# A selective scan's state-0 products on ScalarE, and its carried state added to the input's first column

### What does this kernel compute?

```python
dA = jnp.exp(jnp.einsum('bld,dn->bldn', dt, A))
dBu = jnp.einsum('bld,bln->bldn', dt * xc, Bm)

def step(hst, inp):
    dA_t, dBu_t, C_t = inp
    hst = dA_t * hst + dBu_t
    return (hst, jnp.einsum('bdn,bn->bd', hst, C_t))
...
y = ys.transpose(1, 0, 2) + xc * D
y = y * jax.nn.silu(z)
```

### What does the change do?

1. **State 0.** The four products of state 0 (k = 0 and 16) leave DVE (`mac_dve`, L659) and go to ACT (`init_act`), two ahead of one exp and one ahead of each of the next two, in slots 1 and 17. PE's wait for a free `ht` bank and DVE's first accumulation look to the new event.
2. **The carried state.** In a second half the scans start from 0.0. Instead, POOL multiplies the carried states of a group by the first column of dA (`carried_log`, `carried_state`, with an exp on ACT, `carried_act`; once per group), and after each v product adds 128x3 values to the first column of the three tiles. v is announced after that add.
3. **Places.** New `ORDER`, `LAGS`, spread states (1, 2, 6, 11, 13 where they were 1, 6, 9, 11, 13), `SPREAD_LAG` 5 where it was 3 (POOL's add of a spread chunk comes two slots later), and `BURST_QUOTA` 8 where it was 3 (how many dense DVE parts may follow the second scan of a slot with an ACT burst). The portions of PE are written as 4, 8 and 12 twelfths and are the same thirds as before.

```diff
-SPREAD_LAG = 3
+SPREAD_LAG = 5
-BURST_QUOTA = 3
-SPREAD_MASK = 10818
+BURST_QUOTA = 8
+SPREAD_MASK = 10310
...
-ORDER = ("Y3 Y4 Y5 pad:3:0:3 DT3 pad:5:0:10 DT4 GN0 pad:5:19:6 O0 O1 DT5 O2 MU0 M1.0 pad:1:0:0 "
+ORDER = ("pad:3:1:0 Y3 Y4 Y5 pad:5:0:14 DT3 GN0 pad:5:19:6 O0 DT4 O1 DT5 O2 MU0 M1.0 pad:1:7:5 "
...
@@ scan_pool
-            e_v.inc_by(eng.tensor_tensor(
-                vv[:, k % 2, :, :], wu[:, G3 * g:G3 * g + G3, :],
-                bb[:, k % NBB:k % NBB + 1, :].to_broadcast([P, G3, T]), ALU.mult))
+            js = slice(G3 * g, G3 * g + G3)
+            product = eng.tensor_tensor(
+                vv[:, k % 2, :, :], wu[:, js, :],
+                bb[:, k % NBB:k % NBB + 1, :].to_broadcast([P, G3, T]), ALU.mult)
+            if not u.half:
+                e_v.inc_by(product)
+                return
+            e_vp.inc_by(product)
+            if k == 0:
+                carried_state(eng, u, 0)
+            eng.wait_ge(s_h0, u.b * NG + g + 1)
+            eng.wait_ge(e_vp.sem, u.b * SLOTS + k + 1)
+            first = vv[:, k % 2, :, 0]
+            e_v.inc_by(eng.tensor_tensor(first, first, hl[:, n, js], ALU.add))
+
+        def carried_log(eng, u, g):
+            js = slice(G3 * g, G3 * g + G3)
+            e_dt.wait(eng, u, G3 * g + G3 - 1)
+            eng.tensor_tensor(h0[:, :, :], a_neg[:, js, :],
+                              dt[:, js, 0:1].to_broadcast([P, G3, NS]), ALU.mult).then_inc(s_h0m, 1)
+
+        def carried_state(eng, u, g):
+            js = slice(G3 * g, G3 * g + G3)
+            eng.wait_ge(s_hl, u.b * SLOTS + NS * (g + 1))
+            eng.wait_ge(s_h0e, u.b * NG + g + 1)
+            part = hl[:, :, js]
+            eng.tensor_tensor(part, part, h0[:, :, :].rearrange("p j n -> p n j"),
+                              ALU.mult).then_inc(s_h0, 1)
+
+        def carried_act(eng, u, g):
+            eng.wait_ge(s_h0m, u.b * NG + g + 1)
+            eng.activation(h0[:, :, :], h0[:, :, :], ACT.Exp).then_inc(s_h0e, 1)
...
@@ scan_dve
-            start = hl[:, n, j:j + 1] if u.half else 0.0
...
-                start, ALU.mult, ALU.add))
+                0.0, ALU.mult, ALU.add))
...
+        def init_act(eng, u, k, c):
+            g, n = scan_of(k)
+            if c == 0:
                 e_cc.wait(eng, u)
                 e_yt.wait(eng, u, G3 * g + G3 - 1, back=1)
...
             e_ht.wait(eng, u, CH * k + c)
+            e_in.inc_by(eng.activation(y_part(g, c), ht[c % NHT][:, 0:G3 * P], ACT.Copy,
+                                       scale=ct[:, u.half, c, n:n + 1]))
...
@@ step, the queue of ACT
+                        if (k - 1) % NS == 0 and t >= G3 * k + NDA:
+                            for c in ((0, 1), (2,), (3,))[t - G3 * k - NDA]:
+                                init_act(eng, scan, k - 1, c)
```

More of the change, by code:

```diff
@@ L48 @@
 DVE_QUOTA = 1
+PE_A = 4
+PE_B = 8
 ZB = 3
@@ L77 @@
 DENSE_SLOTS = 31
-SPREAD_LAG = 3
+SPREAD_LAG = 5
 def scan_of(k):
     return k // NS, k % NS
-BURST_QUOTA = 3
-SPREAD_MASK = 10818
+BURST_QUOTA = 8
+SPREAD_MASK = 10310
 def spread(k, c):
     return c == CH - 1 and SPREAD_MASK >> k % NS & 1 == 1
-MACS = [(k, c) for k in range(SLOTS) for c in range(CH) if not spread(k, c)]
+INITS = [(k, c) for k in range(0, SLOTS, NS) for c in range(CH)]
+MACS = [(k, c) for k in range(SLOTS) for c in range(CH) if k % NS and not spread(k, c)]
 SPREADS = [(k, c) for k in range(SLOTS) for c in range(CH) if spread(k, c)]
@@ L389, in layer0 @@
         hl = sb("hl", [P, NS, KD])
+        h0 = sb("h0", [P, G3, NS])
         yy = sb("yy", [P, CH, DI])
@@ L649, in mac_dve @@
             g, n = scan_of(k)
-            if n == 0 and c == 0:
+            earlier = max(m for m in INITS + MACS if m < (k, c) and m[1] == c)
+            if earlier in INITS:
+                e_in.wait(eng, u, INITS.index(earlier))
+            else:
+                e_mac.wait(eng, u, MACS.index(earlier))
+            e_ht.wait(eng, u, CH * k + c)
+            y = y_part(g, c)
+            e_mac.inc_by(eng.scalar_tensor_tensor(
+                out=y, in0=ht[c % NHT][:, 0:G3 * P], scalar=ct[:, u.half, c, n:n + 1], in1=y,
+                op0=ALU.mult, op1=ALU.add))
+        def init_act(eng, u, k, c):
+            g, n = scan_of(k)
+            if c == 0:
                 e_cc.wait(eng, u)
                 e_yt.wait(eng, u, G3 * g + G3 - 1, back=1)
-            if n:
-                e_mac.wait(eng, u, MACS.index(max(m for m in MACS if m < (k, c) and m[1] == c)))
             e_ht.wait(eng, u, CH * k + c)
-            y = y_part(g, c)
-            scale = ct[:, u.half, c, n:n + 1]
-            if n == 0:
-                ins = eng.tensor_scalar(y, ht[c % NHT][:, 0:G3 * P], scale, None, ALU.mult)
-            else:
-                ins = eng.scalar_tensor_tensor(out=y, in0=ht[c % NHT][:, 0:G3 * P], scalar=scale,
-                                               in1=y, op0=ALU.mult, op1=ALU.add)
-            e_mac.inc_by(ins)
+            e_in.inc_by(eng.activation(y_part(g, c), ht[c % NHT][:, 0:G3 * P], ACT.Copy,
+                                       scale=ct[:, u.half, c, n:n + 1]))
         def scan_pe(eng, u, k, c):
@@ L667, in scan_pe @@
             back, last = (0, (at // CH, at % CH)) if at >= 0 else (1, (SLOTS - 1, CH + at))
-            if spread(*last):
+            if last in INITS:
+                e_in.wait(eng, u, INITS.index(last), back=back)
+            elif spread(*last):
                 e_sc.wait(eng, u, SPREADS.index(last), back=back)
@@ L1433, in step @@
                 if name == "pool" and live:
+                    if scan.half and k == 0:
+                        carried_log(eng, scan, 0)
                     scan_pool(eng, scan, k)
+                    if scan.half and k == NS - 4:
+                        carried_log(eng, scan, 1)
+                    if scan.half and k == NS - 2:
+                        carried_state(eng, scan, 1)
                 if name == "pool" and scan and 0 <= k - SPREAD_LAG < SLOTS \
@@ L1443, in step @@
                             scan_act(eng, scan, t)
+                        if scan.half and t == NDA - 1:
+                            carried_act(eng, scan, 0)
                     if not scan.half:
@@ L1452, in step @@
                             scan_pe(eng, scan, k, 1)
-                        dense_pe((k + (third + 1) / 3) * per)
+                        dense_pe((k + (PE_A, PE_B, 12)[third] / 12) * per)
                     if live and k == SLOTS - 1:
@@ L1466, in step @@
                             for c in macs_after(i, k in bursts):
-                                if k >= 1 and not spread(k - 1, c):
+                                if k >= 1 and (k - 1, c) in MACS:
                                     mac_dve(eng, scan, k - 1, c)
```

17 lines of the change are left out of this document (11 added, 6 removed), and 20 rows, old and new, of tables (LAGS, ORDER).

### Where does the old version spend its time?

The page is one execution under the profiler, slowest core; times in us unless marked ns, Lnnn a source line. Parts: engine busy times, 40 slices in busy tenths (PEclk is TensorE's granted clock), DMA queues, the critical chain, the costliest instruction groups (busy, mean ns, idle before and its releaser), DMA issues. The chain is left out here.

```text
span 4198.2 us, 48613 instructions
## 1 busy us (share of the span) xinstructions
PE 3836.2 (91%) x15575; PEld 2300.2 (55%) x15575; DVE 3485.8 (83%) x4627; ACT 2588.7 (62%) x4102; POOL 2585.2 (62%) x1314
## 2 busy tenths in 40 slices
PE   6679898989998989989898989899979979999999
PEld 4344545455444544544544455445544468888887
DVE  5899999999999999999999999999999155555555
ACT  4667676767677776767676767676755233343433
POOL 3778787777878787878787878778876120000000
PEclk8779999999999999999999999999989989999999
DMA  5122222222222222222222222222222511111110
GB/s 179 43 70 66 89 67 85 73 83 78 84 68 88 69 89 88 70 92 66 88 66 89 67 85 80 82 72 88 64 83 74 202 56 53 40 40 40 40 40 36
DMA packets 147748, 317.90 MB, mean 76 GB/s; under 512 B 15388, under 2 KB 15772, under 8 KB 147012
## 3 DMA queue, kind: packets, MB, share of 16 engines
q1 hardware_dynamic: 139936, 281.74, 20.7%
q0 software_dynamic: 6832, 28.99, 1.9%
q10 hardware_dynamic: 756, 4.44, 0.3%
HBM read 289.36 MB, written 25.76 MB: 75 GB/s over the span
## 5 line engine op out<-in xcount | busy, mean ns | idle before, releaser
L575 POOL TENSOR_TENSOR vv<-big,bb 128x1536 f32<-128x1536 f32 x512 | 1767.4, 3453 | 595.1 <-DVE hh L615 579.8
L586 ACT ACTIVATE bank<-big,a_neg 128x512 f32<-128x512 f32 x1536 | 1045.3, 689 | 795.4 <-DVE hh L615 791.2
L675 PEld LDWEIGHTS bank<-ident,hh 128*128 128x128 f32 x6144 | 758.6, 146 | 1092.1 <-DVE yy L661 508.1
L675 PE MATMUL bank<-ident,hh 128*128 128x128 f32 x6144 | 1026.6, 289 | 258.0 <-DVE yy L661 161.9
L661 DVE SCALAR_TENSOR_TENSOR yy<-bank,ct,yy 128x384 f32<-128x384 f32 x1760 | 1036.1, 601 | 135.5 <-PE bank L675 131.8
L615 DVE TENSOR_TENSOR_SCAN hh<-bank,hl,vv 128x512 f32<-128x512 f32 x768 | 972.2, 1273 | 25.5 <-ACT bank L586 14.5
L615 DVE TENSOR_TENSOR_SCAN hh<-bank,vv 128x512 f32<-128x512 f32 x768 | 926.3, 1214 | 37.5 <-POOL vv L575 19.1
L795 PE MATMUL bank<-tt,wring 128*128 128x512 f32 x1152 | 556.4, 596 | 17.1 <-ACT tt L781 16.3
L826 PE MATMUL bank<-hid,wring 128*128 128x512 f32 x1152 | 553.0, 596 | 1.8 <-DVE xr L842 1.8
L1745 POOL DMA_DIRECT2D out<-xb x16 | 12.2, 765 | 777.3 <-DVE xb L1740 777.3
L1696 ACT ACTIVATE big<-bank,vv 128x512 f32<-128x512 f32 x180 | 123.9, 688 | 366.7 <-PE bank L1601 366.7
(11 more groups left out here) (179 smaller groups left out, 5027.1 us busy)
## 6 DMA issues: line engine op xcount, KB each, us to landing
bb<-b_rows SPq DMA_DIRECT2D x512, 256.0 KB, 3.3
wring<-in_w_m SPq DMA_DIRECT2D x192, 384.0 KB, 3.1
xn<-in_x SPq DMA_DIRECT2D x16, 768.0 KB, 4.7
xr<-in_x SPq DMA_DIRECT2D x16, 768.0 KB, 6.1
x_scratch<-xr SPq DMA_DIRECT2D x16, 768.0 KB, 5.1
xb<-x_scratch SPq DMA_DIRECT2D x16, 768.0 KB, 4.5
out<-xb POOLq DMA_DIRECT2D x16, 768.0 KB, 4.0
big<-in_x SPq DMA_DIRECT2D x14, 768.0 KB, 5.5
```

The lines of the kernel that those rows point to most:

```text
L575: e_v.inc_by(eng.tensor_tensor(vv[:, k % 2, :, :], wu[:, G3 * g:G3 * g + G3, :], bb[:, k % NBB:k % NBB + 1, :].to_broadcast([P, G3, T]), A ...
L586: e_da.inc_by(eng.activation(da[t % NDA][:, :], dt[:, j, :], ACT.Exp, scale=a_neg[:, j, n:n + 1]))
L675: ins = eng.transpose(ht[c % NHT][:, i * P:(i + 1) * P], hh[:, k % 2, i, c * P:(c + 1) * P], ident[:, :])
```

### How fast was the old version?

| | us |
|---|---|
| median of three runs | 4197.73 |
| profiled execution | 4199.85 |
| its span in the trace | 4198.2 |
| preparation, to the first scan | 93.4 |
| 16 scanned steps | 3161.3 |
| last post work and layer 1 | 943.5 |
| a full step, second half of an image | 199.6 |
| a full step, first half | 196.6 |
| the last scanned step (no pre work) | 190.5 |

### What was expected?

DVE was taken to set the pace with PE close behind. Terms 32.6 + 8 + 24 + 22 = 86.6 us off 4197.7 gave 4111 us; forecast 4095 to 4132, 8-in-10 range 4077 to 4152.

### Faster or slower?

Run time went down by 0.92%.

The kernel after takes 4160.68 us (median of 4 runs, 4158.58 to 4161.99) against 4197.74 of the kernel before on the same chip: ratio 0.9908, 95% interval 0.9891 to 0.9925. It is faster by 37 us. The prediction said 87, and 4160.7 lies 9 us above its range of 4077 to 4152.

A forecast was written before the change was run, and what follows sets the result against it.

The forecast's parts named there:

- State 0 in slot 1: Slot 1: PE waits for DVE there, so the whole 2.04 us a step passes, 32.6 us in 16 steps.
- State 0 in slot 17: Slot 17: PE is busy throughout and ACT has taps first; 0.5 of 2.04 us a step passes, 8 us.
- my floor for PE: Slot 17: PE needs at least 5.6 of the 6.3 us, so DVE's saving stops at 0.7 us.
- The scans of second halves: Second halves: scans shorter by 0.059 us each; 3.0 us a step passes, 24 us in 8 steps, ends 0 and 45.3.
- the 56% rule: Full steps: of DVE work added or removed evenly, only 3.0 / 5.38 = 56% reaches the step.
- The places: Step ends and slots 14 and 15: new places recover 22 of the 29.8 us DVE waits for v.
- slots 14 and 15 of first halves: POOL's spread add leaves, easing DVE's 1.24 us wait: 8 x 0.95 = 7.6, say 7 us.
- The end of a second half: Step end: POOL's add comes earlier, so 1.0 us of DVE's 1.16 us wait for v goes.
- The end of a first half: Step end: 1.0 us of DVE's wait for v goes, although the carried state takes 1.0 of the 1.8 net back.
- the third move: Pads of slot 12 go to slots 10 and 13, spreading PE's products otherwise; taken as 0, 1 us a step either way.
- The clock: Slot 1: PE's clock is mostly at the lower level (0.55 granted) because it has little to do; no price given.
- PE holds: Rival: only slot 1 and some 8 us at step ends pass, second halves stay near 197 us; 4157 us, chance 0.15.

The follow-up runs named there:

- init_first: Kernel after with ACT's first two products of state 0 (slots 1 and 17) ahead of the convolution taps instead of behind them: 4158.8 us, ratio 0.9905.
- carried_old: Kernel before with only the carried state moved to POOL, scans starting from 0.0, old order and lags: 4197.2 us, ratio 0.9996.
- table_only: Kernel before with the new order, lags, spread states, spread lag and burst quota, neither other part: 4202.0 us, ratio 1.0005.
- both_old: Kernel before with state 0's products on ACT and the carried state on POOL, old order, lags and spread states: 4175.1 us, ratio 0.9949.

### Why was the prediction wrong?

The mechanism, DVE's work passing where PE has room, was right in slots 0 to 2 and in the last step; the sum was too large by 50 us. Point by point:

- **State 0 in slot 1**: 32.6 foretold, slot 1 at 4.7 us foretold; the slot fell to 4.66 and 4.71, and the term measured 36. Right.
- **State 0 in slot 17**: 8 us foretold, from "nothing, or up to a microsecond lost" to 0.7 a step. It costs 0.5 to 0.65 a step. The step that failed was my floor for PE: I took 0.7 us of small waits in slot 17 for room. PE's busy share in the earlier trace rows was 6.30 of 6.30, and it stays so in the slots behind; what slot 17 gave, slot 18 took. The queue on ACT, which I named, is what turned nothing into a loss: with the products ahead of the taps the loss is gone (init_first).
- **The scans of second halves**: 24 us foretold by the 56% rule. carried_old's second halves lost 2.07 us a step, 17 us in eight. Compared stretch by stretch with first halves, the kernel after shows 2.3 (slot 31 apart). The ratio holds between two halves of one kernel. In carried_old slots 3 to 7 passed on 0.17 of 0.9 us of shorter scans and slots 16 to 23 0.36 of 1.4. Mis-sized by 6 us.
- **The places**: 22 us foretold; they give none alone (table_only) and 14 with both parts in place (both_old against the kernel after). The terms: slots 14 and 15 of first halves gave 1.21 us with the change (slot 14 6.23 to 4.92, slot 15 6.78 to 6.88), 0.95 foretold. The end of a second half gave 1.24, 1.0 foretold. The end of a first half, for which I foretold 1.0, lost 1.36: I had put "with one exp on ACT" among costs that are hidden and never looked at what that exp stands behind in its queue. And the third move, the one I put at 0 "with 1 us a step either way", is the large one: I looked at slots 10 to 13 and not at slots 3 to 7, where PE got DT4 and ACT's norm came a slot earlier: together 0.74 us a step at the full clock, of which moving DT4 alone gives back 0.19.
- **The clock**: named in slot 1 as a reason that PE has little to do, given no price. Six low stretches in slots 3 to 7 cost 9 us.

The bill for the 49.6 us between 86.6 and 37, over the 14 full steps between the first and the last (foretold minus measured, from the table above): slots 3 to 7 18 us (about half for the new places there and half for the clock), slots 16 to 23 14 (0.5 hoped for and 0.5 lost), the end of first halves 17, the scans 5, the end of second halves -2, slots 8 to 15 -3, slots 0 to 2 1. That is 50. The first and the last step gave 2 more than foretold, the stretches before and behind the scanned steps 1 less.

Of the rivals, "PE holds" (4157) came nearest in time and had two of its reasons right: the taps on ACT in slot 17, and steps of 195 to 197. Its sign did not show: DVE's wait for PE did not rise above 200 us but fell to 121 (107.5 + 13.5), because most waits are booked on the exps that stand in front of it. I had put 0.15 on it and should have put more: the earlier trace rows spoke for it.
